# Attention scores by pairs of heads, and a new order around them, in a two-layer kernel on eight cores

## The edit

`q_wide` goes. `k_pair` holds, for each pair of heads, the upper and the lower part of k stacked on the 128 partitions; `q_pair` holds, for each pair, the upper part of q twice (against both parts of k), and in a third block the lower part. The first matmul of a pair thus gives upper by upper and lower by upper together over 256 columns, and a second one, over 64 partitions, upper by lower. Two pairs of heads are worked at once in two banks, and `scores`, `times_v` count four steps and not eight. The DMAs that fill the tiles are eight per unit pair from ScalarE's queue (`pair_q_upper`) and eight from SyncE's. At the start, layer 0's first upper casts change engine and grain. In unit 3 the second half of the rough products goes ahead of `v_rows(3, 1)`, `turn_max(1)` ahead of `v_rows_end(3, 1)`, and the tail's VectorE order changes.

```diff
-        q_wide = sb("q_wide", [P, 2, C, 2, HC, T], F32R)
+        q_pair = sb("q_pair", [P, 3, C, 2, 2, T], F32R)
+        k_pair = sb("k_pair", [P, 2, C, 2, T], F32R)
...
-            def spread_q(p):
+            def pair_k(p):
+
+                sp.wait_ge(khi_done, C * (p + 1))
+                sp.wait_ge(klo_done, C * (p + 1))
+                for g in range(2):
+                    own, other = slice(64 * g, 64 * g + 64), slice(64 - 64 * g, 128 - 64 * g)
+                    for rows_to, a in ((own, 0), (other, 1)):
+                        sp.dma_start(k_pair[rows_to, g].bitcast(F32).rearrange("p c s t -> p (c s t)"),
+                                     kT[own, a].bitcast(F32).rearrange("p c s t -> p (c s t)")).then_inc(k_pair_in, 16)
+
+            def pair_q_lower(p):
+
                 if p == 0:
-                    sp.wait_ge(wide_cleared, 3 * C)
+                    sp.wait_ge(wide_cleared, C + 6)
                 sp.wait_ge(qlo_done, C * (p + 1))
-                for j in range(HC):
-                    part = slice(DH * j, DH * j + DH)
-                    sp.dma_start(q_wide[part, :, :, :, j, :].bitcast(F32).rearrange("p a c s t -> p (a c s) t"),
-                                 qT[part].bitcast(F32).rearrange("p a c s t -> p (a c s) t")).then_inc(q_spread_in, 16)
+                for h in range(HC):
+                    part = slice(DH * h, DH * h + DH)
+                    sp.dma_start(q_pair[part, 2, :, :, h % 2, :].bitcast(F32).rearrange("p c s t -> p (c s) t"),
+                                 qT[part, 1].bitcast(F32).rearrange("p c s t -> p (c s) t")).then_inc(q_lower_in, 16)
...
-            for i in range(all_embedding - 3, all_embedding + 1):
+            for i in range(all_embedding - 3, all_embedding):
                 load(i)
-            spread_q(0)
+            pair_k(0)
+            pair_q_lower(0)
+            load(all_embedding)
             load(all_embedding + 1)
             spread_k(1)
-            spread_q(1)
+            pair_k(1)
+            pair_q_lower(1)
...
+            def pair_q_upper(p):
+
+                act.wait_ge(wide_cleared, C + 6)
+                act.wait_ge(qhi_done, C * (p + 1))
+                for h in range(HC):
+                    part = slice(DH * h, DH * h + DH)
+                    for block in (h, (h + 2) % HC):
+                        act.dma_start(q_pair[DH * block:DH * block + DH, h // 2, :, :, h % 2, :].bitcast(F32).rearrange("p c s t -> p (c s) t"),
+                                      qT[part, 0].bitcast(F32).rearrange("p c s t -> p (c s) t")).then_inc(q_upper_in, 16)
...
             x_scale(0)
-            x_upper(0)
-            upper(0, KW, 0)
+            loaded(act, 0)
+            for c in range(2):
+                nc.scalar.copy(w_hi[:, KW, c], raw[:, 0, c * D:(c + 1) * D]).then_inc(first_upper, 1)
...
             q_upper(0, 1)
+            pair_q_upper(0)
...
             q_upper(1, 1)
+            pair_q_upper(1)
...
-            def scores(p, n):
-
-                s, c, bank = n // C, n % C, chunk_bank[n % 4]
-                if n == 0:
+            def scores(p, m):
+
+                s, c0 = m // 2, 2 * (m % 2)
+                banks = [chunk_bank[(2 * m + g) % 4] for g in range(2)]
+                if m == 0:
                     pe.wait_ge(shift_split, p + 1)
-                    pe.wait_ge(q_spread_in, 64 * (p + 1))
+                    pe.wait_ge(k_pair_in, 64 * (p + 1))
+                    pe.wait_ge(q_upper_in, 128 * (p + 1))
+                    pe.wait_ge(q_lower_in, 64 * (p + 1))
                     pe.wait_ge(pick_done, 2)
-                elif n >= 4:
-                    pe.wait_ge(exp_done, 8 * p + n - 3)
-                for k, (ks, qs) in enumerate(((0, 0), (0, 1), (1, 0))):
-                    nc.tensor.matmul(bank, kT[:, ks, c, s, :], q_wide[:, qs, c, s].rearrange("p h t -> p (h t)"),
-                                     start=(k == 0), stop=False)
-                for h in range(HC):
-                    r = s * H + c * HC + h
-                    last = nc.tensor.matmul(bank[:, h * T:(h + 1) * T], pick[:, r:r + 1].broadcast_to([P, T]), shift_rows[:],
-                                            start=False, stop=(h == HC - 1))
-                last.then_inc(score_done, 1)
+                elif m >= 2:
+                    pe.wait_ge(exp_done, 8 * p + 2 * m - 2)
+                for j in range(2):
+                    c = c0 + j
+                    outs = [bank[:, 2 * j * T:2 * (j + 1) * T] for bank in banks]
+                    for g in range(2):
+                        nc.tensor.matmul(outs[g], k_pair[:, g, c, s, :], q_pair[:, g, c, s].rearrange("p k t -> p (k t)"),
+                                         start=True, stop=False)
+                    for g in range(2):
+                        half = slice(64 * g, 64 * g + 64)
+                        nc.tensor.matmul(outs[g], k_pair[half, g, c, s, :], q_pair[half, 2, c, s].rearrange("p k t -> p (k t)"),
+                                         start=False, stop=False)
+                    for g in range(2):
+                        for k in range(2):
+                            r = s * H + c * HC + 2 * g + k
+                            last = nc.tensor.matmul(outs[g][:, k * T:(k + 1) * T], pick[:, r:r + 1].broadcast_to([P, T]), shift_rows[:],
+                                                    start=False, stop=(k == 1))
+                        if j == 1:
+                            last.then_inc(score_done, 1)
...
             for n in range(C):
                 rough(1, n)
-            v_rows(3, 1)
             for n in range(C, 2 * C):
                 rough(1, n)
+            v_rows(3, 1)
+            turn_max(1)
             v_rows_end(3, 1)
-            turn_max(1)
             turn_y(2, 0)
             turn_y(2, 1)
-            for n in range(2 * C):
-                scores(1, n)
-                if n >= 3 and n % 2:
-                    times_v(1, n - 3)
-                    times_v(1, n - 2)
+            for m in range(C):
+                scores(1, m)
+                if m >= 1:
+                    times_v(1, m - 1)
...
             y_read_out(3, 0, 1)
+            y_read_out(3, 1, 0)
             y_norm(3, 0)
-            y_read_out(3, 1, 0)
             y_read_out(3, 1, 1)
             z_form(3, 0)
             y_norm(3, 1)
             u_form(3, 0, 0)
             u_form(3, 0, 1)
+            z_form(3, 1)
             u_lower(3, 0, 0)
-            z_form(3, 1)
             u_lower(3, 0, 1)
-            out_add(2, 0)
             u_form(3, 1, 0)
             u_form(3, 1, 1)
             u_lower(3, 1, 0)
             u_lower(3, 1, 1)
+            out_add(2, 0)
             out_add(2, 1)
```

More of the change, by code:

```diff
@@ L63 @@
 ON_VECTOR = [PLACE["w", 0, m, h] for m in (KW, QW) for h in range(2)] + [PLACE["w", 1, QW, 0], PLACE["w", 1, VW, 0], PLACE["w", 1, VW, 1]]
-UPPERS = [i for i, x in enumerate(PIECES) if x[0] == "w"]
+UPPERS = [i for i, x in enumerate(PIECES) if x[0] == "w" and i > 0]
 ON_POOL = [i for i, x in enumerate(PIECES) if x[0] == "w" and i not in ON_VECTOR]
@@ L266, in build @@
         x_in = [sem(f"x_in{p}") for p in range(PAIRS)]
-        x_second_in, zero_set, attn_done_a = sem("x_second_in"), sem("zero_set"), sem("attn_done_a")
+        x_second_in, zero_set, first_upper = sem("x_second_in"), sem("zero_set"), sem("first_upper")
+        attn_done_a = sem("attn_done_a")
         hot_set, yT_copied, y_back = sem("hot_set"), sem("yT_copied"), sem("y_back")
@@ L270, in build @@
         ring_in = [sem(f"ring_in{r}") for r in range(RING)]
-        (cols_in, rows_in, mask_cols_in, mask_row_in, wide_in, k_spread_in, q_spread_in, stored) = [
-            sem(n) for n in "cols_in rows_in mask_cols_in mask_row_in wide_in k_spread_in q_spread_in stored".split()]
+        (cols_in, rows_in, mask_cols_in, mask_row_in, wide_in, k_spread_in, k_pair_in, q_upper_in, q_lower_in, stored) = [
+            sem(n) for n in "cols_in rows_in mask_cols_in mask_row_in wide_in k_spread_in k_pair_in q_upper_in q_lower_in stored".split()]
         (zeroed, ident_done, ones_done, consts_done, attn_cleared, rows_cleared, rows_step, offsets_formed, rows_done, mask_rows_done, valid_done,
@@ L625, in k_upper @@
                 need(act, k_spread_in, 64 * p)
+                need(act, k_pair_in, 64 * p)
                 part_upper(p, kT, bank_a, QKB + C, h, k_done, khi_done)
             def q_upper(p, h):
-                need(act, q_spread_in, 64 * p)
+                need(act, q_upper_in, 128 * p)
+                need(act, q_lower_in, 64 * p)
                 part_upper(p, qT, bank_b, QKB, h, q_done, qhi_done)
+            def pair_q_upper(p):
[6 more added lines that the diff above has]
+                                      qT[part, 0].bitcast(F32).rearrange("p c s t -> p (c s) t")).then_inc(q_upper_in, 16)
             def expose(p, n):
@@ L666, in clear_wide, with clear_pair @@
                 act.wait_ge(zero_set, 1)
```

(94 more changed lines are left out.)

## The computation

```python
xn = layer_norm(x, norm_w, norm_b)
q = (xn @ q_w + q_b).reshape(Bx, Tx, H, -1)
k = (xn @ k_w + k_b).reshape(Bx, Tx, H, -1)
att = jnp.einsum('bnhl,bmhl->bnmh', q, k)
att = att + (1.0 - mask) * -1000000.0
att = jax.nn.softmax(att, axis=2)
v = ((xn @ v_w + v_b) * src_mask[:, :, None]).reshape(Bx, Tx, H, -1)
y = jnp.einsum('bnmh,bmhl->bnhl', att, v).reshape(Bx, Tx, Dx)
e = jax.nn.silu(emb) @ emb_w + emb_b
scale, shift = jnp.split(e[:, None, :], 2, axis=2)
h = layer_norm(y, sb_norm_w, sb_norm_b) * (1.0 + scale) + shift
h = jax.nn.silu(h) @ out_w + out_b
return x + h
```

## The kernel as it stood

| | us |
|---|---|
| time, median of 2 runs (range) | 180.83 (180.79 to 180.88) |
| the profiled execution | 179.55 |
| its span on the slowest core | 177.8 |
| TensorE matmul busy | 168.0 (95%) |
| VectorE busy | 122.5 (69%) |
| ScalarE busy | 88.2 (50%) |
| GpSimd busy | 61.5 (35%) |
| mean DMA rate | 132 GB/s |

### Profiler output for the unedited kernel

One profiled execution on the slowest core, in us unless ns is written; L12 is line 12 of the kernel. 1 busy time (PEld: TensorE's weight loads), 2 busy tenths in 40 slices (PEclk: granted clock), 3 DMA queues, 4 the chain that ended last, 5 costly groups with the idle time before them and its releaser, 6 DMA issues.

```text
span 177.8 us, 3967 instructions; the slowest of 8 cores (176.1 to 177.8 us)
## 1 busy us (share of the span) xinstructions
PE 168.0 (95%) x1256; PEld 134.9 (76%) x1256; DVE 122.5 (69%) x277; ACT 88.2 (50%) x140; POOL 61.5 (35%) x99
## 2 busy tenths in 40 slices
PE   5999999979999999999999999999999989999792
PEld 5989756767977887799596687668998766678571
DVE  5779899964689988798596497504243678426792
ACT  4789928456574455941560032683335006841440
POOL 6400298920499435072702222040226702001100
PEclk9999999999999999999999999999999999999999
DMA  4899978868533600705998920000022650000014
GB/s 130 206 295 315 297 254 199 258 241 233 194 122 120 202 34 0 234 6 200 275 262 274 193 104 4 0 4 0 4 57 61 124 114 4 0 6 2 0 59 177
DMA packets 12622, 23.39 MB, mean 132 GB/s; under 512 B 1205, under 2 KB 7349, under 8 KB 12602
## 3 DMA queue, kind: packets, MB, share of 16 engines
q1 hardware_dynamic: 12024, 22.04, 42.9%
q10 hardware_dynamic: 578, 1.10, 2.0%
HBM read 18.94 MB, written 1.05 MB: 112 GB/s over the span
## 4 chain that ended last, share of the span: by engine, by line
PE 65%; DMA 10%; ACT 6%; issue 6%; DVE 6%; POOL 3%; SPq 1%; ACTq 1%; DVEq 0%; POOLq 0%
PE bank_a L869 7%; DMA raw<-stream 5%; PE bank_b L869 5%; DMA rows_raw<-rows 5%; PE bank_b L1034 4%; PE bank_a L827 4%; PE bank_a L1123 4%; PE bank_b L1123 4%; POOL w_lo L436 3%; PE bank_t L1055 2%; PE bank_y L1034 2%; PE bank_b L1039 2%; PE bank_b L827 2%; PE bank_t L827 2%; PE bank_a L832 2%
## 5 line engine op out<-in xcount | busy, mean ns | idle before, releaser
L436 POOL TENSOR_TENSOR w_lo<-raw,w_hi 128x512 fp32r<-128x512 f32 x18 | 24.4, 1379 | 38.3 <-ACT w_hi L519 22.7
L519 ACT CAST w_hi<-raw 128x1024 fp32r<-128x1024 f32 x16 | 16.1, 1044 | 3.3 <-PE bank_a L881 3.3
L869 PE MATMUL bank_a<-xT_hi,w_hi 128*128 128x256 f32 x48 | 12.5, 293 | 0.2 <-issue 0.2
L638 ACT ACTIVATE prob<-bank_a,score_off 128x512 f32<-128x512 f32 x8 | 5.4, 686 | 14.0 <-PE bank_a L1127 14.0
L869 PE MATMUL bank_a<-xT_hi,w_lo 128*128 128x256 f32 x48 | 12.0, 282 | 0.0
L407 POOL TENSOR_TENSOR y_rstd<-y_moments,eps 128x1 f32<-128x1 f32 x8 | 1.5, 190 | 28.6 <-DVE y_moments L1451 28.6
L442 POOL TENSOR_TENSOR v<-v,cols_sb 128x512 f32<-128x512 f32 x4 | 4.2, 1040 | 20.7 <-DVE v L1381 20.7
L798 PE MATMUL bank_a<-ident 128*128 128x128 f32 x56 | 9.1, 337 | 1.9 <-POOL ident L452 1.9
L422 POOL TENSOR_TENSOR res<-res,wide_rows 128x512 f32<-128x512 f32 x8 | 10.5, 1338 | 0.0
L1438 DVE RECIPROCAL y_sum<-bank_y 128x16 f32<-128x16 f32 (+1 forms) x5 | 1.2, 232 | 13.3 <-PE bank_y L1164 13.3
L798 PEld LDWEIGHTS bank_a<-ident 128*128 128x128 f32 x56 | 8.8, 250 | 1.9 <-issue 1.9
(11 more groups left out here) (256 smaller groups left out, 482.1 us busy)
## 6 DMA issues: line engine op xcount, KB each, us to landing
raw<-stream SPq DMA_DIRECT2D x32, 512.0 KB, 6.6
q_wide<-qT SPq DMA_DIRECT2D x8, 256.0 KB, 5.4
wide_rows<-wide ACTq DMA_DIRECT2D x2, 512.0 KB, 5.2
k_wide<-kT SPq DMA_DIRECT2D x8, 128.0 KB, 3.9
out<-res SPq DMA_DIRECT2D x4, 256.0 KB, 2.1
res<-x SPq DMA_DIRECT2D x2, 256.0 KB, 3.7
res<-x SPq DMA_DIRECT2D x1, 512.0 KB, 11.9
cols_sb<-cols ACTq DMA_DIRECT2D x1, 46.0 KB, 6.9
```

The source lines that it names most:

```text
L436: nc.gpsimd.tensor_tensor(out=w_lo[:, m, 2 * h + j], in0=raw[:, slot_of(i), j * D:(j + 1) * D], in1=w_hi[:, m, 2 * h + j].bitcast(F32), op ...
L519: nc.scalar.copy(w_hi[:, m, 2 * h:2 * h + 2].rearrange("p c d -> p (c d)"), raw[:, slot_of(i)]).then_inc(w_upper, 1)
L869: return nc.tensor.matmul(out, w[:, m, c, f * P:(f + 1) * P], x[:, c].rearrange("p s t -> p (s t)"), start=start, stop=stop)
```

## Timing with the edit

The kernel now needs 5.0% more time.

| | before | after |
|---|---|---|
| time, median | 180.51 us | 189.92 us |
| ratio to before (95% interval) | | 1.0505 (1.046 to 1.0549) |
| the profiled execution | 179.55 us | 189.76 us |
| its span on the slowest core | 177.8 us | 187.9 us |
| spans of the eight cores | 176.1 to 177.8 us | 179.6 to 187.9 us |

The change is 5% slower; the ratio is taken over the fast runs alone. Cores at a lower granted clock are part of this kernel's effect and not a disturbance of one run: each of its runs has some cores at 0.955 or less.

A forecast was written before the change was run, and what follows sets the result against it. TensorE, busy 95% of the span, was taken to bound the kernel. Scores 4.3, unit 3's order 0.6, tail 1.0 and start 0.2, less 0.5 for the fills, gave 5.6 us, so 175.2 us, range 173.3 to 177.8.

The forecast's parts named there:

- The fills: q's fills in unit 3: ScalarE's eight issues take 5 us, land at 145, just ahead of scores; 0.5 us taken off.
- The scores: Score stages: a chunk takes 0.72 or 0.60 us instead of 0.99; 4.3 us kept of 4.3 to 6.2 over 16 chunks.
- twice 0.6: Score stages: 0.6 us taken off a stage, for the first `times_v` awaiting two exponentials and ScalarE near its limit.
- The order: New order gains about 0.6 us in unit 3, 1.0 in the tail's gap and 0.2 at the start.
- The other side: q's tiles 3 us late in both unit pairs, half-height matmuls costing 512 columns: about 182 us; slower by over 2% 0.03.

## Looking back

### Why the prediction was wrong

I forecast 175.2 us and a gain; the kernel went from 180.51 to 189.92 us. The main cause: the DMAs that fill q's tiles arrive after TensorE has come to the scores, TensorE stands idle 3.0 to 5.4 us a core for them in sum, and behind such a wait its granted clock falls from 2.4 to 1.2 GHz for several microseconds of its densest work. With the sixteen DMAs of q's upper part left out the kernel took 176.73 us; with all of them in place and sixteen spare products on TensorE in each wait it took 184.27 us, of which 7.5 us are the spare products, and its clock stayed up.

- **The fills: the step that failed.** I had eight DMAs on ScalarE's queue issued in 5 us, at the 0.63 us that each of k_wide's took, and landed some 4 us later, "just ahead of the scores" in unit 3, layer 1 of the second pair of sequences; I took off 0.5 us for that and for unit 2. The start and the last 4 us were about right: on core 5, the slowest before, the issue began at 135.00, and TensorE was released 3.8 us after its end. The issue was mis-sized: 8.57 us there, 8.5 to 8.9 on the eight cores. I had left out that SyncE's queue issues q's lower part in the same stretch. Its four DMAs took 4.9 to 5.0 us, and 2.7 to 2.8 with ScalarE's eight left out; what ScalarE's eight take alone was not tried. So q's fills took 12.4 us from 135.00 where TensorE's own work lasted 9.6, and it stood idle 2.8. The traffic is the other part: with 1 MB of it, k_pair's for unit 3, left out, the wait was about 1.3 us shorter and the issue still took 8.2 to 8.6 us. Nor was there room to give: before the change the last bytes of the old 1 MB moved at 144.9 us and the scores began at 146.63, and with the order alone changed the old fills already held the scores up by 0.2 to 0.6 us on five of the eight cores.
- **The clock: left out of the sum.** Before, it was 0.999 or more on every core, and I priced a late tile as its wait alone. Of the slowest core's 187.9 us, 5.1 are the wait. The spans without the fills were 172.6 to 175.1 us, so 187.9 - 5.1 - 175.1 leaves, as an estimate, at least 7.7 us to the clock. A group of four heads took 0.93 us at 2.4 GHz and 1.59 at 1.2.
- **The scores: mis-sized, 4.3 us forecast, about 0.7 measured.** The kernel without the fills of q's upper part took 176.73 us, the one with the old scores and the new order 177.47, in part for waits on q_wide. The 4.3 us were already in the upper half of the forecast's own working, 4.3 to 6.2 less twice 0.6, or 3.1 to 5.0. I forecast 0.60 to 0.72 us for a group that took 0.99 before; it took 0.93. The matmuls over 64 partitions were not free to mix in: the two of a group cost 0.31 us, and the four shifts behind them 0.33 where 0.24 was counted. With full height in their place, and q's upper fills still left out, the group took 0.79 us and the kernel 174.47 us, 2.3 us less.
- **The order: right, and a little low.** I forecast 0.6 us in unit 3, 1.0 in the tail and 0.2 at the start, 1.8 in all. The order alone took 177.47 against 179.87 us, 2.4 us. The start was not tried by itself.
- **The other side.** I named it, tiles 3 us late in both unit pairs and half-height matmuls as dear as ones of 512 columns, and put it at about 182 us; a time slower by over 2% had a chance of 0.03. In the main both came: TensorE waited 2.4 to 2.9 us in unit 3 and 0.6 to 2.7 in unit 2, and two half-height matmuls cost 0.31 us where one of 512 columns cost 0.25. It was priced without the clock, which took the time on to 190 us, and the chance was far too low for a landing that I had put within a microsecond or so of its deadline.

### What to carry to other kernels

Before a change adds DMAs between a producer and a busy TensorE, add up the issue time of all queues that issue in that stretch and the bytes over the rate of the traced stretch, and compare the landing with the moment of use; a microsecond of room is none. Price a new wait of TensorE with the slower clock behind it too: here the wait was 5 us on the slowest core and the loss 13. Fewer columns by partial-height matmuls have to be measured in place, among their full-height neighbours, before they are counted.

### What was not expected of the hardware

- Spare matmuls made a kernel faster: 189.92 us without them, 184.27 with 7.5 us of them in the waits.
- The clock's fall does not follow from the length of the wait alone. In the changed kernel all eight cores waited 2.42 to 2.88 us in unit 3 and all eight fell; in unit 2 waits of 2.04 us and more fell, 1.97 and less did not. But with k_pair's second fill left out a core kept its clock through 2.29 us, and another lost it behind 1.31 us, having lost it once before. With ten spare products in each wait a core lost it behind 1.19 us while others kept it through 1.19 and 1.26. The Trainium skill ("TensorE: Matmul & The Clock Gate", Part 1) says that the gate is set by how busy TensorE has been, with 1.2 GHz when idle and 2.4 when busy; the two speeds of the same group, 1.59 and 0.93 us, agree with that.
- Matmuls over 64 partitions among ones over 128 took longer than full ones of the same columns: 0.31 us for two against 0.24, and 0.09 us more for the four that followed.
- Two queues that issue at once slow each other. Four DMAs of 128 KB in 256 pieces of 512 B held SyncE's queue 2.67 to 2.81 us when ScalarE's queue issued none, and 4.86 to 5.04 us beside eight of its own kind on ScalarE's queue, which took 8.5 to 8.9 us.
